# Second expert stage: transposes in transpose mode, a bf16 bias product, and weighted outputs added by VectorE

## What was changed

The identity product of the output becomes a matmul in transpose mode. The bias product becomes bf16: gate and bias are each split into bf16 parts, six products of parts are laid out along the contraction, and the gates of two rows fill 128 partitions. The router's product is issued in two tiles of 64 columns. The two additions of ScalarE's weighted outputs move from GpSimd to VectorE. The biases are prepared once ahead of the first image of the second layer.

```diff
+EB_PARTS = (0, 1, 2, 0, 1, 0)
-            gateTs = pair("gateTs", [ROWS * E1, 2, 128])
+            gate6 = pair("gate6", [128, OCTET, GP], BF16)
+            gateTs = pair("gateTs", [128, ROWS, 128], BF16)
+            ebias6 = tb("ebias6", [128, 2, 128], BF16)
...
                 def _(sp):
                     sp.dma_start(experts[:], ...).then_inc(ld_experts, 16)
+                    sp.dma_start(eb_in, expert_b).then_inc(ld_eb, 16)
+                    sp.wait_ge(eb_chain, 5)
+                    sp.wait_ge(gate_blank, 3)
+                    for q in range(2):
+                        for k, part in enumerate(EB_PARTS):
+                            at = q * GP + k * E1
+                            sp.dma_start(ebias6[at:at + E1, q, :], eb_part[:, part, :]).then_inc(mv_eb, 16)
... TensorE
+                    pe.wait_ge(mv_eb, 16 * 2 * len(EB_PARTS))
...
-                                for k in range(2):
-                                    mm = t.transpose(gT_ps[:, k, :], gate[p1_][:, k * ROWS:k * ROWS + ROWS, :]
-                                                     .rearrange("p q e -> p (q e)"), ident[:])
+                                for k in range(ROWS):
+                                    mm = t.transpose(gT_ps[:, k, :], gate6[p1_][:, 2 * k:2 * k + 2, :]
+                                                     .rearrange("p q e -> p (q e)"), ident_b[:])
...
                                 for q in range(OCTET):
-                                    mm = t.matmul(lg_ps[:, q, :],
-                                                  xh[p][:, q // ROWS, q % ROWS * 128:q % ROWS * 128 + 128],
-                                                  router[:], start=True, stop=True)
+                                    for at in range(0, 128, COLS):
+                                        mm = t.matmul(lg_ps[at:at + COLS, q, :],
+                                                      xh[p][:, q // ROWS, q % ROWS * 128 + at:
+                                                            q % ROWS * 128 + at + COLS],
+                                                      router[:], start=True, stop=True)
...
                             for q in range(ROWS):
-                                t.matmul(out_ps[:, at], acc[k][:, q, :], ident[:], start=True, stop=False)
-                                mm = t.matmul(out_ps[:, at], ebias[:, q, :], gateTs[p][:, k, :],
+                                t.matmul(out_ps[:, at], acc[k][:, q, :], ident[:], start=True, stop=False,
+                                         is_transpose=True)
+                                mm = t.matmul(out_ps[:, at], ebias6[:, q % 2, :], gateTs[p][:, 2 * k + q // 2, :],
                                               start=False, stop=True)
... GpSimd: the whole block goes
-                                g_.tensor_tensor(ya[k][:, :, 0:2, :], ya[k][:, :, 0:2, :], ya[k][:, :, 2:4, :],
-                                                 ALU.add).then_inc(y_chain, 1)
-                                pool.wait_ge(y_chain, n * 2 + 1 + CREDIT * 2)
-                                g_.tensor_tensor(ys[k][:], ya[k][:, :, 0, :], ya[k][:, :, 1, :], ALU.add)\
-                                  .then_inc(y_chain, 1)
... VectorE, at the end of an octet's routing
                                 link(v.tensor_tensor(gate[p][:], P, spread(p1), ALU.mult))
                                 link.ready()
+                                parts = gate6[p][:].rearrange("p q (k e) -> p q k e", e=E1)
+                                link(v.tensor_copy(parts[:, :, 0:3, :], gate[p][:].unsqueeze(2)
+                                                   .to_broadcast([128, OCTET, 3, E1])))
+                                link.ready()
+                                link(v.tensor_tensor(gate_rest[:], gate[p][:], parts[:, :, 0, :], ALU.subtract))
+                                link.ready()
+                                link(v.tensor_copy(parts[:, :, 3:5, :], gate_rest[:].unsqueeze(2)
+                                                   .to_broadcast([128, OCTET, 2, E1])))
+                                link.ready()
+                                link(v.tensor_tensor(parts[:, :, 5, :], gate_rest[:], parts[:, :, 3, :], ALU.subtract))
+                                link.ready()
... VectorE
                         def sum_up(n, k):
+                            dve.wait_ge(act_part, done(n * OCTET + k * ROWS + ROWS - 1))
+                            v.tensor_tensor(ya[k][:, :, 0:2, :], ya[k][:, :, 0:2, :], ya[k][:, :, 2:4, :],
+                                            ALU.add).then_inc(y_chain, 1)
+                            dve.wait_ge(y_chain, (n * 2 + k) * 2 + 1 + CREDIT * 2)
+                            v.tensor_tensor(ys[k][:], ya[k][:, :, 0, :], ya[k][:, :, 1, :], ALU.add)\
+                             .then_inc(y_chain, 1)
                             dve.wait_ge(y_chain, (n * 2 + k) * 2 + 2 + CREDIT * 2)
```

More of the change, by code:

```diff
@@ L35 @@
 COLS = 64
+GP = 64
+EB_PARTS = (0, 1, 2, 0, 1, 0)
 SLOPE, GAIN = 0.2, float(np.sqrt(2.0).astype(np.float32))
@@ L148, in metaformer_kernel @@
         ident = sb("ident", [128, 128])
+        ident_b = sb("ident_b", [128, 128], BF16)
         center = sb("center", [128, 128])
@@ L171, in metaformer_kernel @@
         desc8 = sb("desc8", [128, E1])
-        ebias = sb("ebias", [ROWS * E1, ROWS, 128])
         pooledT = sb("pooledT", [128, B, E0 + 2])
@@ L224, in metaformer_kernel @@
             fold = tb("fold", [128, 32])
-            n_zero = 10
+            n_zero = 9
             small = [(gw, gate_w), (w2n, w2.rearrange("(c k) o -> c k o", k=TAPS)),
@@ L233, in metaformer_kernel @@
             groups = list(range(128 // RED))
-            n_loads = len(small) + 3 * len(groups) + ROWS
+            n_loads = len(small) + 3 * len(groups)
             filled = n_zero + 11 + 4 * FT
@@ L240, in _ @@
                     g = nc.gpsimd
-                    for t, v in ((w1x, 0.0), (gamma_rep, 0.0), (beta_rep, 1.0), (ebias, 0.0), (stack_rows, 0.0),
+                    for t, v in ((w1x, 0.0), (gamma_rep, 0.0), (beta_rep, 1.0), (stack_rows, 0.0),
                                  (ones_t, 1.0), (zeros_t, 0.0), (ones_b, 1.0), (ones_m, 1.0), (pooledT, 0.0)):
@@ L293, in _ @@
                         sp.dma_start(beta_rep[at, :], in_beta.rearrange("(e a) -> e a", a=1)).then_inc(s_load, 16)
-                    for q in range(ROWS):
-                        sp.dma_start(ebias[q * E1:q * E1 + E1, q, :], expert_b).then_inc(s_load, 16)
                 @block.vector
@@ L303, in _ @@
                     link(v.tensor_scalar(center[:], ident[:], -1.0 / C, None, ALU.add))
+                    link(v.tensor_copy(ident_b[:], ident[:]))
                     link(v.tensor_copy(slots16[:], slots_i[:]))
@@ L1458, in metaformer_kernel @@
             gate_std = pair("gate_std", [128, OCTET, E1])
-            gateTs = pair("gateTs", [ROWS * E1, 2, 128])
+            gate6 = pair("gate6", [128, OCTET, GP], BF16)
+            gate_rest = pr2
+            gateTs = pair("gateTs", [128, ROWS, 128], BF16)
+            eb_in = upc[0][0:E1, 0, 0:128]
+            eb_rest = upc[0][0:E1, 1, 0:128]
+            eb_part = upc[1][0:E1, 0, 0:192].bitcast(BF16).rearrange("e (k c) -> e k c", k=3)
+            ebias6 = tb("ebias6", [128, 2, 128], BF16)
             acc = [t[:] for t in pair("acc", [128, ROWS, C])]
@@ L1470, in metaformer_kernel @@
             ld_experts = nsem("ld_experts")
+            ld_eb = nsem("ld_eb")
+            eb_chain = nsem("eb_chain")
+            mv_eb = nsem("mv_eb")
+            gate_blank = nsem("gate_blank")
             w_centred = nsem("w_centred")
@@ L1506, in metaformer_kernel @@
             st_out = [nsem(f"st_out{u}") for u in range(2)]
-            ROUTES = 25
+            ROUTES = 29
             ROUTE0 = 2 * CREDIT
@@ L1514, in metaformer_kernel @@
             lg_ps = bank[2][:, 0:OCTET * E1].rearrange("p (q e) -> p q e", e=E1)
-            gT_ps = bank[2][0:ROWS * E1, 128:384].rearrange("p (k t) -> p k t", k=2)
+            gT_ps = bank[2][:, 128:384].bitcast(BF16).rearrange("p (k t) -> p k t", k=ROWS)
             out_ps = bank[3]
@@ L1882, in _ @@
                     dve.sem_inc(route, ROUTE0)
+                    dve.sem_inc(y_chain, CREDIT * 2)
                     dve.sem_inc(grp_chain, CREDIT * 2)
@@ L1886, in _ @@
                     dve.sem_inc(dve_part, CREDIT * DVE_EXPERTS)
+                    for t_ in (ebias6, gate6[0], gate6[1]):
+                        v.memset(t_[:], 0.0).then_inc(gate_blank, 1)
+                    dve.wait_ge(gate_blank, 3)
+                    dve.wait_ge(ld_eb, 16)
+                    link = Chain(dve, eb_chain, 0)
+                    link(v.tensor_copy(eb_part[:, 0, :], eb_in))
+                    link(v.tensor_tensor(eb_rest, eb_in, eb_part[:, 0, :], ALU.subtract))
+                    link(v.tensor_copy(eb_part[:, 1, :], eb_rest))
```

(2 more changed lines are left out.)

## The program it belongs to

```python
def _L1_ffn_ref(x, router_w, router_b, expert_w, expert_b):   # x: 8 x 16384 x 128, 8 experts
    router_probs = softmax(x @ router_w + router_b, axis=-1)
    top_p, top_i = top_k(router_probs, 2)
    top_p = top_p / sum(top_p, axis=-1, keepdims=True)
    expert_out = einsum('bnd,edc->bnec', x, expert_w) + expert_b
    gathered = take_along_axis(expert_out, top_i[..., None], axis=2)
    return einsum('bnk,bnkc->bnc', top_p, gathered)
...
t = t + _L1_ffn_ref(_ln_t(t), ...)
```

## Baseline

| what | value |
|---|---|
| time, median of 3 runs | 9558.52 us (9558.17 to 9562.82) |
| profiled execution, its own time | 9550.42 us |
| profiled execution, span | 9548.8 us |
| mean granted TensorE clock | 0.921 of full speed |
| PE busy | 8448.9 us (88%) |
| DVE busy | 7180.0 us (75%) |
| ACT busy | 4825.3 us (51%) |
| POOL busy | 3049.4 us (32%) |

### Profiler output for the unedited kernel

One profiled execution on the slowest core, in us unless ns is written; L12 is line 12 of the kernel. 1 busy time (PEld: TensorE's weight loads), 2 busy tenths in 40 slices (PEclk: granted clock), 3 DMA queues, 4 the chain that ended last, 5 costly groups with the idle time before them and its releaser, 6 DMA issues.

```text
span 9548.8 us, 196305 instructions
## 1 busy us (share of the span) xinstructions
PE 8448.9 (88%) x55984; PEld 4958.0 (52%) x56104; DVE 7180.0 (75%) x15993; ACT 4825.3 (51%) x13746; POOL 3049.4 (32%) x2338
## 2 busy tenths in 40 slices
PE   5978879788797769998998998998998998998999
PEld 1323323233232257656656756755855855854865
DVE  7888888888888726776676686687687677677677
ACT  3445445454444425554564564564565555555555
POOL 3755738466484660130130030031031022022013
PEclk8988889898898859999999998998998998999999
DMA  1423324233242360110010010010010011011000
GB/s 51 123 73 105 94 70 128 65 112 89 78 119 67 96 192 14 41 59 6 35 62 11 23 66 18 15 66 26 9 65 33 0 63 43 0 54 52 1 35 36
DMA packets 612562, 547.94 MB, mean 57 GB/s; under 512 B 55377, under 2 KB 478833, under 8 KB 612017
## 3 DMA queue, kind: packets, MB, share of 16 engines
q1 hardware_dynamic: 570208, 470.45, 16.2%
q10 hardware_dynamic: 36864, 67.13, 1.8%
q0 software_dynamic: 5120, 6.34, 0.2%
HBM read 242.98 MB, written 204.24 MB: 47 GB/s over the span
## 4 chain that ended last, share of the span: by engine, by line
PE 55%; DVE 4%; ACT 1%; issue 1%; DMA 0%; POOL 0%; SPq 0%; DVEq 0%; POOLq 0%
PE duo L1745 18%; PE duo L1610 10%; PE bank L1649 8%; PE bank L1595 5%; PE bank L1733 4%; PE bank L1732 4%; PE bank L1711 2%; DVE stat_all L1900 2%; PE bank L1694 1%; PE duo L1614 1%; ACT dnc L1795 1%; PE bank L1656 1%; PE bank L1702 0%; DVE acc L2130 0%; DMA tok<-img 0%
## 5 line engine op out<-in xcount | busy, mean ns | idle before, releaser
L1872 POOL TENSOR_TENSOR dnc<-dnc 128x1024 f32<-128x1024 f32 x256 | 600.3, 2345 | 5041.9 <-ACT dnc L1852 5041.9
L1745 PE MATMUL duo<-experts,xh 128*128 128x512 f32 x4096 | 1956.0, 617 | 14.0 <-DVE acc L2130 9.6
L1852 ACT ACTIVATE dnc<-duo,gate_std 128x128 f32<-128x128 f32 x4096 | 1168.9, 369 | 771.6 <-PE duo L1745 712.8
L1924 DVE SCALAR_TENSOR_TENSOR act_in<-act_in 128x532 f32<-128x532 f32 x1024 | 730.0, 713 | 671.4 <-ACT act_in L1779 671.4
L1745 PEld LDWEIGHTS duo<-experts,xh 128*128 128x128 f32 x4096 | 738.9, 195 | 864.2 <-issue 595.9
L719 PE MATMUL bank<-psum_in,ident 128*128 128x512 f32 x2048 | 1070.6, 606 | 20.3 <-DVE x L1059 11.9
L1610 PE MATMUL duo<-up_mat,upc 128*128 128x266 f32 x4096 | 1084.4, 393 | 4.2
L2130 DVE SCALAR_TENSOR_TENSOR acc<-duo,gate_std,acc 128x128 f32<-128x128 f32 x3072 | 1059.1, 345 | 24.4
L947 POOL TENSOR_TENSOR psum_in<-prod 128x512 f32<-128x512 f32 x768 | 956.5, 1274 | 253.8 <-DVE prod L1069 253.7
L1069 DVE TENSOR_TENSOR prod<-duo,xn 128x1024 f32<-128x1024 f32 x768 | 893.6, 1218 | 78.1 <-PE duo L709 60.2
L1779 ACT ACTIVATE act_in<-duo,bias_g 128x532 f32<-128x532 f32 x1024 | 721.4, 704 | 407.9 <-PE duo L1610 407.9
(11 more groups left out here) (284 smaller groups left out, 14530.3 us busy)
## 6 DMA issues: line engine op xcount, KB each, us to landing
x_res<-in_x SPq DMA_DIRECT2D x384, 256.0 KB, 2.7
xT_dram<-x1T SPq DMA_DIRECT2D x256, 256.0 KB, 2.7
x_dram<-x1T SPq DMA_DIRECT2D x256, 256.0 KB, 3.0
img<-x_dram SPq DMA_DIRECT2D x128, 512.0 KB, 4.0
tok<-img SPq DMA_DIRECT2D x128, 512.0 KB, 3.5
out<-res ACTq DMA_DIRECT2D x256, 256.0 KB, 2.0
x_in<-in_x SPq DMA_DIRECT2D x128, 256.0 KB, 2.6
first_w<-in_L_ffn_weight SPq DMA_DIRECT2D x64, 256.0 KB, 3.0
```

What stands on the lines that cost most here:

```text
L1745: mm = t.matmul(exp_ps[q % 2][:, h, :], xh[p][:, q // ROWS, q % ROWS * 128:q % ROWS * 128 + 128], experts[:, 4 * h:4 * h + 4, :].rearrange ...
L1852: ins = a.activation(ya[k][:, q % ROWS, e - DVE_EXPERTS, :], exp_ps[q % 2][:, e // 4, (e % 4) * 128:(e % 4) * 128 + 128], ACT.Copy, scale= ...
L1924: v.scalar_tensor_tensor(out=z, in0=z, scalar=SLOPE, in1=z, op0=ALU.mult, op1=ALU.max)\
```

## A guess before measuring

TensorE set the pace and VectorE would become the limit, at 22.2 us an octet instead of 23.6. Saving 179 us over 128 octets and 15 in fills and drains, less 8 for biases, gave 9375 us, range 9270 to 9480.

## Timing with the edit

The edit hardly moved the run time (+0.34%).

| | before | after |
|---|---|---|
| median | 9558.52 us (9550.95 to 9562.82, 7 runs) | 9588.99 us (9586.08 to 9591.88, 7 runs) |
| profiled execution, span | 9548.8 us | 9590.2 us |
| PE busy | 8448.9 us | 7874.4 us |
| DVE busy | 7180.0 us | 7397.2 us |
| POOL busy | 3049.4 us | 2124.5 us |

The ratio is 1.0034, 95% interval 1.0022 to 1.0045: slower by a third of a per cent, where 9375 us had been forecast.

The account below looks back on a forecast made before the run.

Parts of the forecast that it names:

- the last of the sum: Second layer's expert blocks: about 22.2 us an octet instead of 23.6, 1.4 us less, times 128 is 179 us.
- TensorE gets shorter by 4.7 us an octet, and VectorE becomes the limit: Second layer's output blocks: identity products fall from 3.3 to 1.0 us, bias products from 3.3 to about 0.9; VectorE then limits.
- GpSimd's additions had cost VectorE about 3.1 us an octet in two small operations at the end of routing: Two 64-element products at routing's end take 2.2 and 1.3 us while GpSimd adds, otherwise 0.22; about 3.1 us returns.
- The additions, moved to VectorE, cost it 3.7 us an octet: VectorE's moved additions: 1.23 us for 1,024 elements and half that for 512, twice an octet, 3.7 us.
- Splitting the gates costs 1.6 us: VectorE's split of the gates: four dependent operations at 0.35 to 0.45 us each add 1.6 us.
- 21.4 us of work: VectorE's work an octet after the change: 19.2 us occupied, less 3.1, plus 3.7 and 1.6.
- 0.8 us of waiting for ScalarE's exponential: VectorE's wait an octet for the exponential: most of 1.2 us, 0.8 us, stays; waits for TensorE should vanish.
- The forecast's time of 19.2 us in which VectorE was occupied before: VectorE before the change: of 23.6 us an octet it waits 3.1 and 1.2 us and is occupied for 19.2.
- The 15 us for shorter fills and drains: Shorter fills and drains of eight images give back another 15 us.
- the 8 us for preparing the biases: New bias preparation, which holds up the first image load, costs about 8 us once.
- The way to end slower: VectorE keeps 4.3 us of waits through two PSUM buffers: 25.7 us an octet, kernel 9,830 us; chance of slower 0.12.

## Afterwards

### Why the prediction was wrong

**The main cause.** The changed kernel took 9588.99 us because VectorE's loop over pairs of octets (an octet is eight rows of 128 tokens) no longer stayed in its instruction memory. It has 341 instructions instead of 312 and starts 31 places later, so that it touches four blocks of 128 instructions instead of three. Each of the 48 jumps back then waits for code: 243.2 us in all (49 waits in the list), and 479 packets on the instruction queue instead of 247. With nothing but 70 semaphore increments ahead of the images, which move the loop back into three blocks, the same kernel took 9343.95 us. The kernel before, moved by 50 increments into four blocks, went from 9557.08 to 9726.62 us. That the place of the loop is the cause is shown by these two runs and by a shift of the changed kernel by 128 increments, a whole block, which changed nothing (9592.91 us); that an engine holds three such blocks of a loop but not four is worked out from six placements of the loop, not seen directly.

**The step that failed** is the last of the sum: about 22.2 us an octet, 1.4 us less than before, times 128. It took all that VectorE does in an octet to be the instructions' durations and the waits for other engines, with no term for the code of the longer loop. Measured in the last image, octets of the changed kernel take 22.2 and 25.2 to 26.2 us in turn, the longer one with the jump; in the images before, where the next one is loaded meanwhile, the longer one takes 25.6 to 28.9 us. The missing term is 245 us, more than the whole forecast gain of 183 us. Some 200 us of it are the longer waits at the jumps; the rest includes TensorE's clock, which often fell to half behind such a jump. One example: after 4.92 us of idle time eight expert products took 6.72 us at a granted clock of 0.50, and the next eight 3.65 us at full clock.

**TensorE gets shorter by 4.7 us an octet, and VectorE becomes the limit: right.** The output blocks fell from 3.3 to 0.7 us each, 5.2 us an octet, somewhat more than forecast. In the kernel shifted by 70 TensorE waits for VectorE's gates and sums (22.1 and 22.2 us in fifteen octets) and no longer sets the pace.

**GpSimd's additions had cost VectorE about 3.1 us an octet in two small operations at the end of routing: right.** These fell from 2213 and 1306 ns to 216 and 225 ns, 3.1 us together. The Trainium skill, page GPSIMD Engine Reference, section Specifications, has GpSimd's SBUF interfaces shared with VectorE's, with contention for VectorE instructions that read two SBUF inputs. The trace agrees: both operations read two SBUF tiles, and both ran long only while GpSimd added; in the eight octets of the kernel before in which no addition of GpSimd fell beside them they took 0.225 us each.

**The additions, moved to VectorE, cost it 3.7 us an octet: right,** 3.82 us by the durations of 1217 and 692 ns, twice. **Splitting the gates costs 1.6 us: mis-sized.** The four operations take 1.2 us, from the start of the first at 9371.52 us of the trace to that of the next operation behind them at 9372.70.

**About 22.2 us an octet, where the code stays loaded: right in size, partly by luck.** With the loop shifted by 70 an octet takes 22.3 us and the kernel 9343.95 us, a gain of 213 us where 183 us had been forecast, inside the range. But the forecast had 21.4 us of work, 0.8 us of waiting for ScalarE's exponential and nothing for TensorE. In that kernel the exponential costs VectorE 0.1 us an octet (11.3 us over the second layer), the experts' products 0.7 us (88.5 us) and the wait for its own gates 0.5 us (63.3 us): the waits were too low by about 0.5 us and the work too high by about as much, most of it the split. The forecast's time of 19.2 us in which VectorE was occupied before is 19.3 by its own terms, 23.6 less 4.3. The 15 us for shorter fills and drains and the 8 us for preparing the biases were not measured apart.

**The way to end slower was named wrongly.** It let VectorE keep its 4.3 us of waits for TensorE and ScalarE. In the changed kernel these fell, from 411.6 to 71.1 us for TensorE's products and from 139.2 to 42.9 us for the exponential, though most of the latter had been expected to stay; the wait that came was of another kind. A part of them returns with the additions on GpSimd: the kernel shifted by 70 with those alone moved back took 9517.19 us, 173 us more. The long operations then stand in the tail of the routing, which TensorE and ScalarE wait for: TensorE is idle there for 3.57 us instead of 1.41, and its granted clock falls to 0.50 behind it, so that a row of experts takes 3.38 instead of 1.94 us. With GpSimd still adding, the relief of TensorE, the split and the rest brought 40 us; moving the additions brought the other 173 us.

### What to carry to other kernels

Count the instructions of a loop body on each engine, register and semaphore instructions too, and see on which blocks of code it lies: 29 instructions more in a body of 312, which also began 31 places later, cost 245 us here, and moving the loop by 70 instructions gave it back. In a trace such a loss is a wait of some microseconds under "issue" at the first instruction of each pass, with more packets on the instruction queue; look for both before blaming the work that was added. And price an addition on another engine by the place where it falls: two operations of 0.2 us became 3.5 us in the serial tail of the routing. Then look at TensorE's granted clock behind the tail: where TensorE had been idle for 3.57 us it was half, and the next row of experts took 1.4 us longer.

### What the runs showed of the hardware

- VectorE's code came in transfers of 8 KB, which fit blocks of 128 instructions. In the last image, loops of 312, 328 and 341 instructions on three blocks ran without a single transfer within a pass; on four blocks they took about five transfers a pass.
- At the jump back of the changed kernel the wait was 3.7 to 5.9 us in the seven images in which the next one was loaded, and 3.3 to 3.6 us in the last image, in which none was. That the other transfers lengthen it was not tested.
- TensorE's granted clock: in the kernel with GpSimd's additions back, 0.50 right after 3.57 us of idle time, at the gates of nearly every octet; with the additions on VectorE, 1.00 through the same place after 1.41 us of idle time. In the changed kernel it was 0.50 after 4.92 us of idle time behind a jump. At half clock a row of experts took 3.38 us, at full clock 1.94 us.
- Beside an addition of 2.34 us on GpSimd, VectorE's addition of two SBUF tiles of 64 elements took 2.17 us, beside one of 1.26 us a product of such tiles took 1.30 us; alone each takes 0.22 us. They ended 0.08 us after GpSimd's.
